# Cross-attention logits: one head on each half of TensorE's rows, maxima turned by VectorE

**Trace summary.** The page is one execution under the profiler, slowest core; times in us unless marked ns, Lnnn a source line. Parts: engine busy times, 40 slices in busy tenths (PEclk is TensorE's granted clock), DMA queues, the critical chain, the costliest instruction groups (busy, mean ns, idle before and its releaser), DMA issues.

```text
span 1071.1 us, 17626 instructions
## 1 busy us (share of the span) xinstructions
PE 1049.3 (98%) x4960; PEld 867.1 (81%) x4960; DVE 876.3 (82%) x1425; ACT 742.5 (69%) x1290; POOL 732.3 (68%) x579
## 2 busy tenths in 40 slices
PE   6999999999999999999999999999999999999998
PEld 6889977888888888888887888888787788888867
DVE  8768779988888888889997998888787788888873
ACT  5556768776776767677776877776767667777661
POOL 2012459787777868687776868687776768687673
PEclk9999999999999999999999999999999999999999
DMA  7966655363646544354747564453647554353542
GB/s 291 330 208 190 198 161 180 110 172 83 168 125 187 145 134 134 105 171 113 219 118 217 160 176 127 112 152 83 180 114 199 120 142 130 110 156 82 145 127 99
DMA packets 101646, 165.36 MB, mean 154 GB/s; under 512 B 34192, under 2 KB 40496, under 8 KB 100400
## 3 DMA queue, kind: packets, MB, share of 16 engines
q1 hardware_dynamic: 101216, 164.22, 53.0%
q10 hardware_dynamic: 336, 0.02, 0.0%
HBM read 103.83 MB, written 26.28 MB: 121 GB/s over the span
## 4 chain that ended last, share of the span: by engine, by line
PE 93%; DMA 2%; POOL 1%; SPq 1%; DVE 1%; issue 1%; ACT 1%; POOLq 0%; DVEq 0%
PE bank L626 31%; PE bank L551 31%; PE bank L610 10%; PE bank L575 5%; PE bank L588 5%; PE bank L682 2%; DMA qa<-qa 2%; PE bank L667 2%; PE bank L664 2%; PE bank L690 2%; PE bank L598 1%; POOL p_lo L1146 1%; SPq L460 0%; PE bank L618 0%; ACT qa L747 0%
## 5 line engine op out<-in xcount | busy, mean ns | idle before, releaser
L1146 POOL TENSOR_TENSOR p_lo<-probs,p_hi 128x512 fp32r<-128x512 f32 x256 | 326.0, 1294 | 122.4 <-ACT p_hi L831 122.3
L747 ACT CAST qa<-bank 64x512 fp32r<-64x512 f32 x256 | 148.9, 582 | 239.2 <-PE bank L551 234.3
L1126 POOL TENSOR_TENSOR o_f<-o_f,bc 128x512 f32<-128x512 f32 x128 | 165.7, 1295 | 173.0 <-DMA bc<-rows_d 172.8
L955 DVE TRANSPOSE_TENSOR_REDUCE mred<-bank 128x16 f32<-128x512 f32 x256 | 167.8, 693 | 85.4 <-PE bank L575 85.2
L626 PE MATMUL bank<-o_hi,wo_hi 128*128 128x512 f32 x512 | 210.2, 411 | 0.0
L626 PE MATMUL bank<-o_lo,wo_hi 128*128 128x512 f32 x512 | 200.2, 391 | 0.0
L626 PE MATMUL bank<-o_hi,wo_lo 128*128 128x512 f32 x512 | 200.1, 391 | 0.0
L947 DVE TENSOR_TENSOR qb<-bank,qa 64x512 fp32r<-64x512 f32 x256 | 171.1, 669 | 8.6 <-ACT qa L747 4.6
L1053 DVE TENSOR_TENSOR o_f<-bank,o_f 64x512 f32<-64x512 f32 x256 | 169.6, 662 | 5.4 <-ACT o_f L838 1.4
L1133 POOL TENSOR_TENSOR o_lo<-o_f,o_hi 128x512 fp32r<-128x512 f32 x124 | 164.2, 1324 | 8.6 <-ACT o_hi L849 4.7
L1039 DVE TRANSPOSE_TENSOR_REDUCE dsum<-probs 128x16 f32<-128x512 f32 x256 | 162.5, 667 | 0.4 <-ACT probs L824 0.4
(11 more groups left out here) (130 smaller groups left out, 1521.3 us busy)
## 6 DMA issues: line engine op xcount, KB each, us to landing
bc<-rows_d SPq DMA_DIRECT2D x128, 256.0 KB
qa<-qa SPq DMA_DIRECT2D x128, 128.0 KB, 2.4
qb<-qa SPq DMA_DIRECT2D x128, 128.0 KB, 2.4
x_f<-x_d SPq DMA_DIRECT2D x36, 256.0 KB, 4.3
x_f<-xT SPq DMA_DIRECT2D x32, 256.0 KB, 4.2
res<-xT SPq DMA_DIRECT2D x32, 256.0 KB, 4.4
x_d<-res SPq DMA_DIRECT2D x32, 256.0 KB, 4.5
res<-x_d SPq DMA_DIRECT2D x28, 256.0 KB, 4.3
```

Source lines behind the costliest of these rows:

```text
L747: nc.scalar.copy(qa[0:D, buf, h, :], q_bank(k)[h * D:(h + 1) * D, :]).then_inc(qhi_done, 1)
L955: nc.vector.tensor_reduce(mred[:, buf, 16 * h:16 * h + 16], lg_ps[buf][h][:, :].rearrange("p (b q) -> p b q", q=32), AX_X, ALU.max, apply_ ...
L1126: nc.gpsimd.tensor_tensor(o_f[:, k % OBUF, :], o_f[:, k % OBUF, :], bc[:, k % BBUF, :], ALU.mult).then_inc(on_done, 1)
L1146: nc.gpsimd.tensor_tensor(p_lo[:, h, :], probs[:, h, :], p_hi[:, h, :], ALU.subtract).then_inc(plo_done, 1)
```

**Timings so far.**

| | before |
|---|---|
| median of 3 runs | 1072.9 us |
| the profiled execution | 1072.86 us, span 1071.1 us |
| TensorE busy, matmuls | 1049.3 us (98%) |
| VectorE busy | 876.3 us (82%) |
| ScalarE busy | 742.5 us (69%) |
| GpSimd busy | 732.3 us (68%) |
| TensorE's granted clock | 1.00 in every stretch of 100 us |
| chain of waits, share of the span | PE 93%, DMA 2%, POOL 1% |

**Reference program.**

```python
q = hidden_states @ Wq                      # (2, 2048, 512) @ (512, 1024)
k = encoder_hidden_states @ Wk              # (2, 128, 1024) @ (1024, 1024)
v = encoder_hidden_states @ Wv
# split into 16 heads of 64
logits = jnp.einsum('bhqd,bhkd->bhqk', q, k) * scale
col_bias = jnp.zeros((HW, T), logits.dtype)
col_bias = col_bias.at[:, token_indices_A].set((-SUPPRESS * (1.0 - mask_A))[:, None])
col_bias = col_bias.at[:, token_indices_B].set((-SUPPRESS * (1.0 - mask_B))[:, None])
probs = jax.nn.softmax(logits + col_bias[None, None, :, :], axis=-1)
out = jnp.einsum('bhqk,bhkd->bhqd', probs, v)
out = out.transpose(0, 2, 1, 3).reshape(B, HW, HEADS * HEAD_DIM) @ Wo + bo + hidden_states
```

**Patch.** The logits of the two heads of a pair are now taken from partitions 0 to 63 and 64 to 127 of the tiles in which k and q lie by nature: three matmuls of 64 rows for each head, in turn. The mask rows (4, at partitions 0 and 32) and the row of maxima (1, at partitions 64 and 96) get matmuls of their own into the same PSUM banks; the row matmuls of pair k stand right ahead of the mask matmuls of pair k+1. The two DMA copies of q are gone, ScalarE rounds q in one instruction instead of two, and so does VectorE for the low part. The maxima are turned by VectorE in four transposes of 32 x 32, each from one partition group into partitions 0 to 31, and the row goes out by two DMAs instead of one. The diff, without semaphore declarations, pool constants and some of the load code:

```diff
--- before.py
+++ after.py
     UNIT = PAIRS + 2
@@ -69,15 +68,19 @@
 
 
 
-        ka = sb("ka", [P, 2, PAIRS, T], F32R)
-        kb = sb("kb", [P, 2, PAIRS, T], F32R)
+        k_hi_s = sb("k_hi_s", [P, PAIRS, T], F32R)
+        k_lo_s = sb("k_lo_s", [P, PAIRS, T], F32R)
 
         vv = sb("vv", [P, H, 2, D], F32R)
         x_f = sb("x_f", [P, XT, Q], F32)
         x_hi = sb("x_hi", [P, 2, XT, Q], F32R)
         x_lo = sb("x_lo", [P, 2, XT, Q], F32R)
-        qa = sb("qa", [P, 2, 2, Q], F32R)
-        qb = sb("qb", [P, 2, 2, Q], F32R)
+        q_hi_s = sb("q_hi_s", [P, 2, Q], F32R)
+        q_lo_s = sb("q_lo_s", [P, 2, Q], F32R)
+
+
+        rows = sb("rows", [P, 2, Q], F32R)
+        row_w = sb("row_w", [P, LAYERS, T], F32R)
         probs = sb("probs", [P, 2, Q], F32)
...
         p_lo = sb("p_lo", [P, 2, Q], F32R)
@@ -94,6 +97,7 @@
         mred = sb("mred", [P, 2, 32], F32)
         ident = sb("ident", [P, P], F32)
         warm = sb("warm", [P, 1], F32)
+        mt = ident[0:32, :].rearrange("r (b q) -> r b q", q=32)
         comb = sb("comb", [P, 32], F32)
         bo_s = sb("bo_s", [P, LAYERS, XT], F32)
...
         def sum_bank(n):
@@ -314,14 +313,14 @@
                     sp.wait_ge(y_out[t], 16 * (c - NCH + 1))
                 sp.dma_start(x_f[:, t, :], src[t * P:(t + 1) * P, col:col + Q]).then_inc(x_in[t], 16)
 
-            def load_sup(c, buf):
+            def load_sup(c):
                 at = c % CPB * Q
 
-                need(sp, lga_done, 2 * (PAIRS * (c - 1) + 6 + buf) + 2)
-                sp.dma_start(qa[EXT:EXT + 4, buf, :, :].bitcast(F32),
-                             sup_d[:, at:at + Q].unsqueeze(1).to_broadcast([4, 2, Q])).then_inc(sup_in[buf], 16)
-
-            def load_k(c, half, dst):
+                need(sp, lga_done, 2 * PAIRS * (c - 1))
+                for to in (0, 32):
+                    sp.dma_start(rows[to:to + 4, c % 2, :].bitcast(F32), sup_d[:, at:at + Q]).then_inc(sup_in[c % 2], 16)
+
+            def load_k(c, half, low):
                 l, b = c // NCH, c // CPB % B
                 ms = slice(half * 4, half * 4 + 4)
 
@@ -329,22 +328,15 @@
                     sp.wait_ge(k1_out, 16 * K_STORES)
                 else:
                     sp.wait_ge(k_out, 16 * K_STORES)
-                need(sp, lg_done, 2 * (PAIRS * (c - 1) + 4 * half + 4))
-                low, done = (slice(0, HALF), ka_in) if dst is ka else (slice(HALF, D), kb_in)
-                for k_d, rows, at in ((kh_d, slice(0, D), 0), (kl_d, low, D)):
-                    sp.dma_start(dst[at:at + rows.stop - rows.start, :, ms, :].rearrange("d h m t -> d h (m t)").bitcast(F32),
-                                 k_d[l, :, b, ms, :].rearrange("(h d) m t -> d h (m t)", h=2)[rows, :, :])\
-                      .then_inc(done[half], 16)
-
-            def load_ext(c, half):
-                if c == 0:
-                    sp.dma_start(ka[EXT:P, :, :, :].rearrange("r h m t -> r (h m) t").bitcast(F32),
-                                 ext_d[0, :, :].unsqueeze(1).to_broadcast([R, H, T])).then_inc(ext_in[0], 16)
-                else:
-                    need(sp, lg_done, 2 * (PAIRS * (c - 1) + 4 * half + 4))
-                    for h in range(2):
-                        sp.dma_start(ka[EXT:P, h, 4 * half:4 * half + 4, :].bitcast(F32),
-                                     ext_d[1, :, :].unsqueeze(1).to_broadcast([R, 4, T])).then_inc(ext_in[half], 16)
+                need(sp, lga_done, 2 * (PAIRS * (c - 1) + 4 * half + 4))
+                to, k_d, done = (k_lo_s, kl_d, klo_in) if low else (k_hi_s, kh_d, khi_in)
+                sp.dma_start(to[:, ms, :].rearrange("p m t -> p (m t)").bitcast(F32),
+                             k_d[l, :, b, ms, :].rearrange("p m t -> p (m t)")).then_inc(done[half], 16)
...
                 need(sp, pv_done, PAIRS * (c - 1) + 4 * half + 4)
@@ -429,27 +421,18 @@
             sp.wait_ge(ext_out, 16 * LAYERS)
             sp.wait_ge(sup_out, 16 * 4)
             sp.wait_ge(pool_c, POOL_CONSTS)
-            load_ext(0, 0)
-            for buf in range(2):
-                load_sup(0, buf)
+            load_ext()
+            load_sup(0)
             load_group(0)
-
-            def dup_q(k):
-                buf = k % 2
-
-                sp.wait_ge(qhi_done, 2 * k + 2)
-                need(sp, lga_done, 2 * (k - 2) + 2)
-                sp.dma_start(qa[D:EXT, buf, :, :].bitcast(F32), qa[0:HALF, buf, :, :].bitcast(F32)).then_inc(dupa_in[buf], 16)
-                need(sp, lg_done, 2 * (k - 2) + 2)
-                sp.dma_start(qb[D:EXT, buf, :, :].bitcast(F32), qa[HALF:D, buf, :, :].bitcast(F32)).then_inc(dupb_in[buf], 16)
 
             def max_row(k):
                 buf = k % 2
 
                 sp.wait_ge(mrow_done, k + 1)
                 need(sp, lg_done, 2 * (k - 2) + 2)
-                sp.dma_start(qb[EXT:EXT + 1, buf, :, :].rearrange("p h (b q) -> p (h b) q", q=32).bitcast(F32),
-                             mrow[:, buf, :].bitcast(F32)).then_inc(mrow_in[buf], 16)
+                for h in range(2):
+                    sp.dma_start(rows[64 + 32 * h:65 + 32 * h, buf, :].rearrange("p (b q) -> p b q", q=32).bitcast(F32),
+                                 mrow[16 * h:16 * h + 16, buf, :].bitcast(F32)).then_inc(mrow_in[buf], 16)
 
             def rows_of(n):
...
                     load_res(TOTAL - 1, s - 4)
@@ -536,11 +512,9 @@
                     pe.wait_ge(k_lo_done, 4)
                 if k == 0:
                     pe.wait_ge(w_lo_done, TILES.index((None, XT - 1)) + 1)
-                if k == 2:
-                    pe.wait_ge(mrow_done, 1)
                 before = k - 1 if k > 2 else k - 2
-                need(pe, qhi_done, 2 * before + 2)
-                need(pe, qlo_done, 2 * before + 2)
+                need(pe, qhi_done, before + 1)
+                need(pe, qlo_done, before + 1)
                 for n in range(3 * XT):
                     wt, xx = ((wq_hi, x_hi), (wq_lo, x_hi), (wq_hi, x_lo))[n // XT]
                     t = n % XT
@@ -552,50 +526,45 @@
                 mm.then_inc(q_done, 1)
 
 
-            def logits_a(k):
+
+            def logits(k):
                 c, i, buf = k // PAIRS, k % PAIRS, k % 2
                 if c % CPB == 0 and i % 4 == 0:
-                    pe.wait_ge(ka_in[i // 4], 32 * (c // CPB + 1))
-                if k == 0:
-                    pe.wait_ge(ext_in[0], 16)
-                if c == NCH and i % 4 == 0:
-                    pe.wait_ge(ext_in[i // 4], 32 if i else 48)
-                if i < 2:
-                    pe.wait_ge(sup_in[buf], 16 * (c + 1))
-
-                pe.wait_ge(dupa_in[buf], 16 * (k // 2 + 1))
+                    pe.wait_ge(khi_in[i // 4], 16 * (c // CPB + 1))
+                    pe.wait_ge(klo_in[i // 4], 16 * (c // CPB + 1))
                 need(pe, p_done, 2 * (k - 2) + 2)
-                need(pe, mrow_done, k)
                 if k > 2 and (k - 2) % 4 == 0:
                     pe.wait_ge(rec_done, (k - 2) // 4)
                 if k == 1:
                     pe.wait_ge(v_done, 2)
+                for n, (kk, qq, done) in enumerate(((k_hi_s, q_hi_s, qhi_done), (k_lo_s, q_hi_s, qhi_done),
+                                                    (k_hi_s, q_lo_s, qlo_done))):
+                    pe.wait_ge(done, k + 1)
+                    for h in range(2):
+                        at = slice(h * D, (h + 1) * D)
+                        pe.matmul(lg_ps[buf][h][:, :], kk[at, i, :], qq[at, buf, :], start=(n == 0), stop=False,
+                                  skip_group_check=True)
+
+
+            def mask_rows(k):
+                c, i, buf = k // PAIRS, k % PAIRS, k % 2
+                if k == 0:
+                    pe.wait_ge(ext_in, 32)
+                if i == 0:
+                    pe.wait_ge(sup_in[c % 2], 32 * (c // 2 + 1))
                 for h in range(2):
-                    pe.wait_ge(qhi_done, 2 * k + h + 1)
-                    pe.matmul(lg_ps[buf][h][:, :], ka[:, h, i, :], qa[:, buf, h, :], start=True, stop=False,
+                    at = slice(32 * h, 32 * h + 4)
+                    pe.matmul(lg_ps[buf][h][:, :], row_w[at, c // NCH, :], rows[at, c % 2, :], start=False, stop=False,
                               skip_group_check=True).then_inc(lga_done, 1)
 
-            def logits_b(k):
-                c, i, buf = k // PAIRS, k % PAIRS, k % 2
-                if c % CPB == 0 and i % 4 == 0:
-                    pe.wait_ge(kb_in[i // 4], 32 * (c // CPB + 1))
-
-                pe.wait_ge(dupb_in[buf], 16 * (k // 2 + 1))
-                pe.wait_ge(mrow_in[buf], 16 * (k // 2 + 1))
+            def max_rows(k):
+                buf = k % 2
+                pe.wait_ge(mrow_in[buf], 32 * (k // 2 + 1))
                 pe.wait_ge(mred_done, 2 * k + 2)
                 for h in range(2):
-                    pe.wait_ge(qlo_done, 2 * k + h + 1)
-                    pe.matmul(lg_ps[buf][h][:, :], kb[:, h, i, :], qb[:, buf, h, :], start=False, stop=True,
```

(121 more changed lines are left out.)

**Predicted.** TensorE, busy 98%, was taken as the bound: 0.11 us a step saved against about 0.28 us for three form changes, net +0.17 us, +22 us over 128 steps. Forecast 1095 us, range 1058 to 1150.

**Outcome.** New time over old: 1.062, so slower.

The changed kernel takes 1139.15 us (median of 4 runs, 1138.73 to 1141.0) against 1072.68 us before (4 runs). The ratio is 1.062, with a 95% interval of 1.059 to 1.064: slower by 66.5 us.

What follows compares the result with a forecast made beforehand.

Steps and rivals of the forecast that it cites:

- TensorE bounds, so only its own gain or loss counts: Whole kernel: TensorE is busy 98% of the span, a steady step taking 7.40 us of back-to-back matmuls.
- The ten small matmuls fit into four slots: Logits and rows of a step: six 64-row matmuls take three slots, four row matmuls may share a fourth; 0.92 us.
- The transpose costs TensorE 0.11 us: Transpose of the maxima before the change: 0.34 us between its neighbours' starts less one 0.23 us slot, about 0.11 us.
- Each change of form costs somewhat over half of 0.16 us, 0.28 us for three: TensorE's step going 128 rows to 64, to 32 and back: an estimated 0.28 us lost each step.
- the stated upper bound of 0.16 each: Most that a change of row form was said to cost TensorE: 0.39 - 0.23 us, the last matmul running out.
- the same sum: TensorE's step: 0.11 us saved, about 0.28 us lost to three form changes, net +0.17 us, over 128 steps +22 us.
- The range: Kernel time 1058 to 1150 us; all saved gives 1059 us, nothing running together 1235 us, one chance in ten.
- The central 1095 us: Forecast time of the whole changed kernel, with +22 us over 128 steps; slower by over 0.5% given 0.59.
- VectorE, ScalarE and the queue get lighter and don't matter: Other engines: VectorE trades one 0.67 us subtraction for four small transposes, ScalarE and queue get lighter; neither is the bound.
- one wait of 1.4 us: Copies of q between partitions, before the change: TensorE waited for them only once in 800 us, 1.4 us.

**Why the prediction was right in direction and too small in size.**

**The main cause.** The kernel became 66.5 us slower because TensorE, which was already the bound, now changes its row form, the 128, 64 or 32 rows for which its matmuls are set up, three times in each of 128 steps (128 rows to 64, to 32, and back), and each change costs it 0.21 us: 0.63 us a step, less the 0.11 us of the transpose that went, 0.52 x 128 = 67 us. The number that shows it: with as many slots of matmuls, but all in the 128-row form (the mask left out, the heads added together), the kernel took 1061 us, 81 us less than the changed one; with the same matmuls in an order that changes form five times a step instead of three it took 1196 us, 53 us more. Both differences are taken from ratios to the kernel before, since the kernel before itself took 1075.4 us beside these runs.

**TensorE bounds, so only its own gain or loss counts: right.** It was busy 98% before and after, and between 200 and 1000 us no matmul of the changed kernel waited on another engine.

**The ten small matmuls fit into four slots: right.** A slot is the 0.227 us between the starts of two matmuls of 512 columns. Heads on the two halves of the rows stream together, and so do the four matmuls of one and four rows; each group took one slot of 0.23 us. But the logits and rows took four slots before, too, so the packing could save nothing but the transpose.

**The transpose costs TensorE 0.11 us: right in most steps.** With four slots in one form and no transpose the step was 7.25 us, against 7.38 to 7.40 before. In every fourth step, where two matmuls of 32 columns stand beside the transpose, its removal saved only 0.01 us. It is not always given back either: with VectorE's transposes put into the kernel before, and TensorE's transpose taken out, the time was 1.002 of the kernel before. The ordinary step fell to 7.25 us there too, but late steps ate the gain: 17.6 us in 109 steps, against 6.7 us in the kernel before. Some stood where VectorE was 97% busy, the longest where the DMA engines were 82% busy and VectorE 86%.

**Each change of form costs somewhat over half of 0.16 us, 0.28 us for three: this is the step that failed.** It measured 0.21 us, 0.63 us for three, more than twice as much and over the stated upper bound of 0.16 each. Padding the rows to the 64-row form, which takes one change away and adds one slot of 0.227 us, gave the same time (both 1.062 of the kernel before). The bound counted only one side of a change: the last matmul running out before the next may start, 0.39 less 0.23 us. In the trace the first matmul of a new form starts about 0.10 us late. The other part was missing from the sum: while the form stays, weights are loaded 0.22 us ahead, behind the matmul that streams; the first load of a new form starts together with its matmul and adds another 0.1 us in the open. That the load makes up this second part is read from those starts and from the first matmul's 0.49 us in the place of 0.39; no run tried it by itself. With 0.21 in the place of 0.09 us the same sum gives 1073 + 67 = 1140 us, against 1139.15. That this is so close is partly luck, as three things that the sum leaves out nearly cancel. In the fourth steps the transpose gave nothing back, which makes the steady loss 0.55 us a step on average, 70 us in all. The kernel before had late steps, 6.7 us of the 109 looked at, and the changed one none. And eight steps between about 150 and 215 us took 6.6 us longer where 4.4 was due.

**The range.** 1058 to 1150 us held the time, but by its margin: no sum stood behind its upper end, and three changes at the full 0.16 us would have made 1120 us. The central 1095 us rested on the mis-sized term.

**VectorE, ScalarE and the queue get lighter and don't matter: half right.** ScalarE fell from 742.5 to 680.8 us. VectorE rose from 876.3 to 915.5 us, as the four transposes (102.2 us in all) and the maximum over tokens (48.6 us against 35.7) cost more than the subtraction saved (82.6 us); with a step of 7.90 us it had room for that. The two copies of q between partitions mattered a little: the prediction named one wait of 1.4 us, but from the 17th to the 125th step the kernel before had ten late steps, 6.7 us together, and the changed kernel, whose DMA engines were busy 33% of the time against 51%, had none. How much of this the copies caused was not separated.

**What to carry to other kernels.**

Where TensorE is the bound, count changes of row form as matmuls: one change cost 0.21 us, about a slot of 512 columns, so packing small matmuls pays only if it saves more slots than it adds changes, or if work of one form from several steps is put together. Stacking small parts on 128 rows, as the kernel before did, holds the form and is worth two copies by DMA, which cost at most the 6.7 us of late steps in the 109 looked at. A part of a change that frees the bounding engine is not yet a gain: the 0.13 us that the ordinary step won by moving the transpose to VectorE was lost again where VectorE or the DMA engines had no room. Look for late steps, and not only at the mean.

**What the runs showed of the hardware that was not expected.**

A change of row form took about 0.2 us of TensorE wherever it stood: 128 to 64, 64 to 32, 32 to 128 and 64 to 128. Its two parts were about equal, a late start of 0.09 to 0.10 us and a weight load of about 0.1 us that is not hidden. Padding one- and four-row matmuls with zero rows to stay in the 64-row form cost a slot and saved a change, and the time stayed within the interval.

TensorE counts as busy through short stalls: between 200 and 300 us the changed kernel shows 100.00 us busy of 100, though in each step of 7.90 us its matmuls' starts fell 0.63 us behind the slots. The distance between starts shows a stall that the busy share hides.

About 2 us of the 66.5 came in a short stretch, with a lower clock in it. The changed kernel's granted clock was 0.97 between 100 and 200 us, where it was 1.00 in the kernel before; its windows, and the matmul before which it fell:

```profile
100.00:200.00 100.00, 96.32 (x562) 77.25 (x561) 80.42 (x149) 63.17 (x103) 57.91 (x43) 0.97 0.41 128
200.00:300.00 100.00, 100.00 (x486) 73.83 (x485) 83.09 (x169) 61.24 (x108) 69.02 (x55) 1.00 0.31 92
...
167.89 0.79 PE L566 MATMUL bank<-rows,row_w 1*128 1x512 f32 x2 [3.50 <-DMA rows<-tok]
```

TensorE had stood idle for 3.50 us, waiting for the DMA of the maxima row. After it the output projection's matmuls started 0.43 us apart until about 173 us, close to twice the 0.23 us of before, which is the lower level of the clock (1.2 GHz). The kernel with all four slots in one form has the same dip (0.98) and a wait for this row too, so this most likely belongs to the way of the maxima and not to the changes of form. From 200 us on the clock was 1.00 in both.
